# Head attention: scores from 32-row slices of unmasked keys, in segments of two query tiles

## Chip, cores and metric

One Trainium2 chip, all 8 of its cores. Each core gets one sequence of the batch of eight (512 tokens of 128 channels) and runs the whole network on it; the cores exchange nothing. The metric is device time in microseconds of the slowest core, 536.33 us before (median of 2 runs, 536.20 and 536.45).

## The reference, cut to what matters

Four layers, each an attention and a feed-forward part with a residual and a layer norm behind it. Three of the four attentions (layers 0, 1 and 3, "a0", "a1", "a3" here) have 16 heads of 8 channels; these three are what the change touches. Layer 2's attention has one head and is left as it is.

```python
# per head h: q, k, v are [512, 8]; layers 0 and 3 rotate q and k first
scores = einsum('bhqd,bhkd->bhqk', q, k) / sqrt(8)
# layer 0: no mask.  layer 1: / temperature + slope*(k-q), causal.  layer 3: causal
attn = softmax(scores, axis=-1)
out  = einsum('bhqk,bhkd->bhqd', attn, v)          # then @ W_out + bias, residual, layer norm
```

## The kernel before, in words

`attention_phase` is called once for each of a0, a1 and a3. P = 128 is a tile of tokens, NT = 4 tiles, HG = 4 heads make a group, NG = 4 groups, and a head takes R = 32 rows of a transposed tile. Those rows hold its 8 channels three times, as high and low parts, so that products of the rounded type fp32r come out nearly as exact as fp32, and behind them (from column SHIFT) a few rows for biases and for the row maximum that softmax subtracts.

**Setting up.** x is transposed, projected to q, k, v (in a0 and a1 a product of two rows, `ones_row` with the bias parts, adds the bias), rotated by VectorE and GpSimd, split in high and low parts, and then each group of four heads of q and of k is transposed by TensorE (PE) to `qT[g]` and the key bank, 128 rows of four heads. PE contracts over all 128 rows, so for one head the other three must be zero on one side: `k_maskT[g][:, j, :]` holds the keys of head j and zeros elsewhere. Four such copies of 128x512 per group are written, by ScalarE (`MASKS_HERE` of them, line 391), by VectorE in group 0 (line 556) and by GpSimd (line 465), with `head_mask` as the scale. `head_mask` is loaded by the last of the first DMAs, and VectorE's wait at the end of the opening block (line 2051, `wait_ge(loaded, 3 * 16)`) covers it.

**The loop.** It is written out by hand as a row of slots. A slot holds one *max unit* and, LAG slots behind it, one *exp unit*. A max unit (`max_unit`, products of line 255) computes scores with queries in the rows for one tile t of queries and as many heads as fit in a PSUM bank; under a causal mask only the keys 0 to (t+1)*128 are computed, and a second product (line 273: identity times a triangle of -1e30, 128x128, bf16) adds the mask on the diagonal block. VectorE takes the maximum of each row (line 575). When a group's units are done, VectorE writes the negated maximum as two parts into `q_cat` (lines 581 and 583, with drains around them), signals `shift_ready`, and PE transposes q once more, now with the shift (`into_turn`), which ScalarE copies to `q_shiftT` (line 427). An exp unit (`exp_unit`, also line 255, its masks line 294) computes the transposed scores with keys in the rows and the maximum subtracted within the product; ScalarE takes the exponential (line 435) to one of 16 slots of `probs`. Some slots later `times_v` (line 304) multiplies them with v, four heads side by side in the array, each on 32 columns of it, accumulating in bank ACC over the key tiles kt. At a group's end ScalarE copies ACC to `outT` (line 418), PE transposes it back, VectorE divides by the sum (lines 563 and 565).

A max unit may start when the bank of three units before is read (`max_done`), an exp unit when that of three before is (`exp_done`). In a0 each group has 16 units of one head and 512 columns, LAG = 20. In a1 and a3 units of tile 0 hold four heads, of tile 1 two, of tiles 2 and 3 one: 11 units per group, LAG = 14. Every score product but those of a0 is followed by a mask product.

**The end.** All four tiles of `heads` are transposed, copied (line 441), multiplied with w_out (line 366), added to the residual (line 595); then statistics and layer norm (lines 54 to 63, 600). `keep_clock_up` puts products of zeros (line 73) where PE would stand idle.

## Time and profile before

| | us |
|---|---|
| median of the timed runs | 536.33 |
| the profiled execution, whole | 529.51 |
| its span on the slowest core (core 5) | 528.0 |
| spans of the eight cores | 516.8 to 528.0 |
| mean granted TensorE clock of the cores | 0.954 to 0.974 |

The profile shows one execution on core 5. The span runs from the first to the last instruction; the execution's own time is 1.5 us more. Steps are worked out within this execution, and its time stands 6.8 us (1.3%) under the median of the timed runs. The head attentions take some 9.5 to 104 us (a0), 189 to 264 us (a1) and 365 to 443 us (a3) of the span. In the timeline a matmul's length is its latency, and two in a row overlap; the distance from one start to the next tells what it takes of PE.

### The profile page before, as it was taken

The numbers are of one execution on the slowest core, as the hardware profiler recorded it, in microseconds if no ns is written. First come the engines' busy times: TensorE is split into PE (matmuls) and PEld (weight loads), VectorE is DVE, ScalarE is ACT, GpSimd is POOL, SyncE is SP. The second block draws the span as 40 slices with busy tenths as digits, with TensorE's granted clock in tenths as the row PEclk, the third lists the DMA queues.
The fourth block names the chain that finished last, engine by engine and source line by source line (L and its number), as shares of the span: only waits on it lengthen the run. The fifth ranks groups of instructions, "written<-read, shape, count | busy, mean of one in ns | idle before, by whom it ended". The sixth has DMA issues, their size and how long they took to land. (4 is left out here: it accounts for less than half of the span.)

```text
span 528.0 us, 8596 instructions; the slowest of 8 cores (516.8 to 528.0 us)
## 1 busy us (share of the span) xinstructions
PE 458.9 (87%) x2392; PEld 285.5 (54%) x2392; DVE 309.2 (59%) x628; ACT 277.5 (53%) x503; POOL 168.4 (32%) x140
## 2 busy tenths in 40 slices
PE   5988998898899789999979879887999998769993
PEld 1554553364577546665547735554666554446662
DVE  3488771357999746754153225664675504684984
ACT  1175668277776326646455412361475563845761
POOL 3146000047699213600025000351370000432760
PEclk9799999978999989999999999899999999897997
DMA  4970000000000041000000011000700000000000
GB/s 114 241 248 1 1 2 1 1 1 2 1 1 0 1 153 66 2 1 2 1 0 1 0 35 42 2 1 17 302 1 2 1 1 0 1 2 0 2 1 21
DMA packets 6261, 16.80 MB, mean 32 GB/s; under 512 B 1956, under 2 KB 4656, under 8 KB 5576
## 3 DMA queue, kind: packets, MB, share of 16 engines
q1 hardware_dynamic: 6216, 16.25, 9.7%
q8 instruction: 22, 0.36, 0.3%
q14 instruction: 23, 0.19, 0.1%
HBM read 15.98 MB, written 0.26 MB: 31 GB/s over the span
## 5 line engine op out<-in xcount | busy, mean ns | idle before, releaser
L575 DVE TENSOR_REDUCE a_neg_max<-a_banks 128x1 f32<-128x512 f32 (+3 forms) x152 | 94.8, 658 | 40.0 <-PE a_banks L273 30.0
L435 ACT ACTIVATE a_probs<-a_banks 128x512 f32<-128x512 f32 (+1 forms) x152 | 81.8, 578 | 43.0 <-PE a_banks L294 30.4
L255 PE MATMUL a_banks<-a_k_maskT,a_qT 128*128 128x512 f32 (+3 forms) x192 | 71.1, 409 | 4.4 <-ACT a_qT L397 1.8
L255 PE MATMUL a_banks<-a_q_shiftT,a_k_maskT 128*128 128x512 f32 (+3 forms) x192 | 67.5, 398 | 0.8 <-ACT a_q_shiftT L427 0.7
L255 PEld LDWEIGHTS a_banks<-a_k_maskT,a_qT 128*128 128x128 f32 x192 | 36.5, 194 | 31.0 <-issue 30.0
L480 POOL TENSOR_TENSOR a_rstd<-a_var_eps,neg_half 128x4 f32<-128x4 f32 x3 | 3.1, 1038 | 146.7 <-DVE a_var_eps L63 146.7
L1494 POOL TENSOR_TENSOR m_hid_lo<-m_gelu,m_hid_hi 128x512 fp32r<-128x512 f32 x23 | 32.9, 1449 | 39.7 <-DVE m_hid_hi L1546 22.8
L255 PEld LDWEIGHTS a_banks<-a_q_shiftT,a_k_maskT 128*128 128x128 f32 x192 | 36.7, 195 | 10.3 <-issue 9.2
L304 PE MATMUL a_banks<-a_probs,v_heads 128*32 128x512 f32 (+3 forms) x384 | 40.1, 496 | 0.8 <-ACT a_outT L418 0.7
L73 PE MATMUL a_banks<-zeros 128*128 128x512 bf16 x144 | 36.8, 400 | 3.3 <-PEq L2029 3.3
L465 POOL TENSOR_SCALAR a_k_maskT<-a_kT,head_mask_sb 128x512 fp32r<-128x512 f32 x18 | 27.9, 1565 | 12.1 <-ACT a_kT L395 12.1
L971 POOL TENSOR_TENSOR m_up<-m_gate,m_up 128x512 f32<-128x512 f32 x21 | 29.0, 1384 | 8.0 <-ACT m_gate L952 8.0
L1467 ACT ACTIVATE m_gelu<-m_hid_bank,m_b_sb 128x512 f32<-128x512 f32 x32 | 21.7, 684 | 13.4 <-PE m_hid_bank L664 10.5
L963 POOL TENSOR_TENSOR m_w_lo<-weights,m_w_hi 128x384 fp32r<-128x384 f32 x20 | 25.1, 1262 | 11.4 <-ACT m_w_hi L903 11.4
L662 PE MATMUL m_out_bank<-m_hid_hi,m_w_hi 128*128 128x512 f32 x51 | 21.2, 416 | 8.5 <-POOL m_hid_lo L1494 3.8
L273 PE MATMUL a_banks<-mask_qk_sb,ident_b_sb 128*128 128x128 bf16 x128 | 28.5, 230 | 0.0
L294 PE MATMUL a_banks<-mask_kq_sb,ident_b_sb 128*128 128x128 bf16 x128 | 28.3, 230 | 0.0
L563 DVE RECIPROCAL a_r_sum<-a_banks 128x16 f32<-128x16 f32 x12 | 3.0, 254 | 40.7 <-PE a_banks L219 40.7
L73 PEld LDWEIGHTS a_banks<-zeros 128*128 128x128 bf16 x144 | 14.4, 102 | 18.2 <-issue 6.5
L1004 DVE TENSOR_TENSOR m_hid_lo<-m_up,m_hid_hi 128x512 fp32r<-128x512 f32 x22 | 23.7, 1087 | 0.9 <-ACT m_hid_hi L926 0.9
L391 ACT ACTIVATE a_k_maskT<-a_banks,head_mask_sb 128x512 fp32r<-128x512 f32 x24 | 15.5, 702 | 15.1 <-PE a_banks L219 15.1
L926 ACT ACTIVATE m_hid_hi<-m_up 128x512 fp32r<-128x512 f32 x22 | 13.9, 630 | 14.3 <-PE m_out_bank L664 13.0
(367 smaller groups left out, 1005.3 us busy)
## 6 DMA issues: line engine op xcount, KB each, us to landing
weights<-in_m_w SPq DMA_DIRECT2D x1, 4224.0 KB, 17.5
weights<-in_m_w SPq DMA_DIRECT2D x2, 2048.0 KB, 11.1
weights<-in_f_h SPq DMA_DIRECT2D x2, 1024.0 KB, 8.7
a_tables<-in_rope SPq DMA_DIRECT2D x2, 512.0 KB, 4.6
weights<-in_m_w SPq DMA_DIRECT2D x1, 960.0 KB, 4.6
a_w_qkv<-in_a_w_qkv SPq DMA_DIRECT2D x3, 192.0 KB, 3.8
a_tables_sb<-in_a_tables SPq DMA_DIRECT2D x1, 512.0 KB
weights<-in_f_gu SPq DMA_DIRECT2D x1, 512.0 KB, 4.5
```

What stands on the lines that cost most here:

```text
L73: nc.tensor.matmul(bank, const["zeros"][:, 0:P], const["zeros"][:, :], start=True, stop=True)
L255: return nc.tensor.matmul(out, lhs, rhs, start=True, stop=not causal)
L273: m = nc.tensor.matmul(bank[:, t * P:(t + 1) * P], ident_b[:, :], mask_qk[:, :], start=False, stop=True)
L294: m = nc.tensor.matmul(bank[:, 0:P], ident_b[:, :], mask_kq[:, :], start=False, stop=True)
L304: m = nc.tensor.matmul(banks[R * j:R * j + R, ACC, S - lens[kt]:S], v_heads[:, kt, g * HG + j, :], probs[:, (g * NU + u) % RING, i * lens[ ...
L435: nc.scalar.activation(probs[:, n % RING, 0:len(some) * lens[kt]], banks[:, st_bank[n], 0:len(some) * lens[kt]], ACT.Exp, scale=exp_scale) ...
L465: m = nc.gpsimd.tensor_scalar(k_maskT[g][:, j, :], kT[g][:, :], head_mask[:, j:j + 1], None, ALU.mult)
L575: V.tensor_reduce(neg_max[g % 2][:, t, some[0]:some[-1] + 1], banks[:, S1[n % 3], 0:len(some) * k_len[t]].rearrange("p (j k) -> p j k", j= ...
L963: nc.gpsimd.tensor_tensor(w_parts[1][:, k % WRING, :], raw[:, k, :], w_parts[0][:, k % WRING, :], ALU.subtract).then_inc(w_lo_pool, 1)
L971: nc.gpsimd.tensor_tensor(up[k % RING][:, :], gate[k % RING][:, :], up[k % RING][:, :], ALU.mult).then_inc(gated_done, 1)
L1004: V.tensor_tensor(hid[k % HRING][1][:, :], up[k % RING][:, :], hid[k % HRING][0][:, :], ALU.subtract).then_inc(hid_lo, 1)
L1494: nc.gpsimd.tensor_tensor(lo[:, :], gelu[i][:, :], hi[:, :], ALU.subtract).then_inc(lo_by_pool, 1)
```

## The change

- The masked copies of k are gone, and `head_mask`, its DMA and `mask_kq` with them. A score product now contracts over the 32 rows of its head alone: `kT[g][rows_of(j)]` against `qT[g][rows_of(j)]`, with `tile_position=(R*j, 0)`. The mask products stay products over all 128 rows.
- A group is two *segments* of two query tiles, t0 = 0 and 2. A max fill is one head: in a0 one query tile of 512 keys; in a causal phase tiles 0 and 1 together (128 and 256 keys) or one of tiles 2 and 3. An exp fill is one head with two key tiles: 256 and 256 queries in a0; in a causal phase 256 and 128 for t0 = 0, then 256 and 256 (no masks: `on_diagonal` is false), then 256 and 128.
- There are 64 fills of each kind in a0 and 48 in a1 and a3, LAG is 12 everywhere, and exp fills take the heads in the order 2, 3, 0, 1.
- VectorE writes each maximum straight into `q_cat` (one reduction per tile and head; k_cat holds -1 against it), and PE transposes the two tiles of a segment two slots after its last max fill.
- The output of the last group goes out in two pieces, and the rows' last part (transposes, w_out, residual, statistics) in two halves, with three products of zeros in place of five at both places.
- The opening block waits for two DMAs (x and the identity).

```diff
-                for i, j in enumerate(some):
-                    at = i * k_len[t]
-                    bank = banks[:, S1[n % 3], at:at + k_len[t]]
-                    m = scores(bank, j, False, g, qT[g], slice(t * P, (t + 1) * P), slice(0, k_len[t]))
+                for t, at, keys in max_fills(t0)[f]:
+                    m = nc.tensor.matmul(banks[:, S1[n % 3], at:at + keys], qT[g][rows_of(j), t * P:(t + 1) * P],
+                                         kT[g][rows_of(j), 0:keys], start=True, stop=not causal,
+                                         tile_position=(R * j, 0))
                     if causal:
-                        m = nc.tensor.matmul(bank[:, t * P:(t + 1) * P], ident_b[:, :], mask_qk[:, :],
+                        last = at + keys
+                        m = nc.tensor.matmul(banks[:, S1[n % 3], last - P:last], ident_b[:, :], mask_qk[:, :],
                                              start=False, stop=True)
...
+                masked = on_diagonal(i, f)
+                for kt, at, col in exp_fills(t0)[f]:
+                    width = queries(t0, col)
+                    m = nc.tensor.matmul(banks[:, ST[n % 3], at:at + width], kT[g][rows_of(j), kt * P:(kt + 1) * P],
+                                         q_shiftT[g][rows_of(j), col:col + width], start=True,
+                                         stop=not masked, tile_position=(R * j, 0))
+                    if masked:
+                        m = nc.tensor.matmul(banks[:, ST[n % 3], at:at + P], mask_qk[:, :], ident_b[:, :], start=False,
+                                             stop=True)
...
-                act.wait_ge(kT_psum, g + 1)
-                for j in range(MASKS_HERE[g]):
-                    m = nc.scalar.activation(k_maskT[g][:, j, :], banks[:, K_BANK[g], :], ACT.Copy,
-                                             scale=head_mask[:, j:j + 1])
-                m.then_inc(some_masked, 1)
...
-            for g in range(1, NG):
-                pool.wait_ge(kT_ready, g)
-                for j in range(MASKS_HERE[g], HG):
-                    m = nc.gpsimd.tensor_scalar(k_maskT[g][:, j, :], kT[g][:, :], head_mask[:, j:j + 1], None, ALU.mult)
-                m.then_inc(k_masked, 1)
...
-            dve.wait_ge(k_copy_psum, 1)
-            for j in range(MASKS_HERE[0], HG):
-                m = V.tensor_scalar(k_maskT[0][:, j, :], banks[:, K_COPY_BANK, :], head_mask[:, j:j + 1], None, ALU.mult)
-            m.then_inc(k_masked, 1)
+            dve.wait_ge(kT_psum, 1)
+            V.tensor_copy(kT[0][:, :], banks[:, K_BANK[0], :]).then_inc(first_kT_ready, 1)
...
+                for t, at, keys in max_fills(t0)[f]:
+                    m = V.tensor_reduce(q_cat[:, t, g * HG + j, SHIFT:SHIFT + 1], banks[:, S1[n % 3], at:at + keys], AX.X,
+                                        ALU.max)
+                m.then_inc(max_done, 1)
...
-                if u == NU - 1:
-                    dve.drain()
-                    shift = q_cat[:, :, heads_of(g), SHIFT:SHIFT + 2]
-                    V.tensor_copy(shift[:, :, :, 0].bitcast(F32R), neg_max[g % 2][:, :, :])
-                    dve.drain()
-                    V.tensor_tensor(shift[:, :, :, 1], neg_max[g % 2][:, :, :], shift[:, :, :, 0],
-                                    ALU.subtract).then_inc(shift_ready, 1)
...
-                dve.wait_ge(loaded, 3 * 16)
+                dve.wait_ge(loaded, 2 * 16)
```

In a1's loop, PE before: score products (line 255) and masks (273 and 294), all over 128 rows, here four heads of tile 0 and two of tile 1 beside exp units.

```order
L255 MATMUL a_banks<-a_k_maskT,a_qT 128x128
L273 MATMUL a_banks<-mask_qk_sb,ident_b_sb 128x128
L255 MATMUL a_banks<-a_k_maskT,a_qT 128x128
L273 MATMUL a_banks<-mask_qk_sb,ident_b_sb 128x128
L255 MATMUL a_banks<-a_q_shiftT,a_k_maskT 128x256
L294 MATMUL a_banks<-mask_kq_sb,ident_b_sb 128x128
L255 MATMUL a_banks<-a_q_shiftT,a_k_maskT 128x256
L294 MATMUL a_banks<-mask_kq_sb,ident_b_sb 128x128
```

The same loop of a1 on PE in the changed kernel, where lines 279 and 302 are products over 32 rows, 284 and 306 over 128, and 323 is the product with v:

```order
L279 MATMUL a_banks<-a_kT,a_qT 128x384
L284 MATMUL a_banks<-mask_qk_sb,ident_b_sb 128x128
L302 MATMUL a_banks<-a_q_shiftT,a_kT 128x256 x2
L323 MATMUL a_banks<-a_probs,v_heads 32x256 x4
L323 MATMUL a_banks<-a_probs,v_heads 32x128 x4
L279 MATMUL a_banks<-a_kT,a_qT 128x512
L284 MATMUL a_banks<-mask_qk_sb,ident_b_sb 128x128
L302 MATMUL a_banks<-a_q_shiftT,a_kT 128x256
L306 MATMUL a_banks<-ident_b_sb,mask_qk_sb 128x128
L302 MATMUL a_banks<-a_q_shiftT,a_kT 128x128
L306 MATMUL a_banks<-ident_b_sb,mask_qk_sb 128x128
```

Masks keep their number and their place behind a score product; what stands ahead of each of them is now a product over 32 rows. The exp fills of the middle kind (`x2`) have none.

In a0's loop, PE before: every product with a score in it is over 128 rows and 512 columns.

```order
L255 MATMUL a_banks<-a_q_shiftT,a_k_maskT 128x512
L255 MATMUL a_banks<-a_k_maskT,a_qT 128x512
L255 MATMUL a_banks<-a_q_shiftT,a_k_maskT 128x512
L255 MATMUL a_banks<-a_k_maskT,a_qT 128x512
L255 MATMUL a_banks<-a_q_shiftT,a_k_maskT 128x512
```

In the changed kernel that stretch of PE's queue in a0 reads so, with a transpose of two tiles (line 234) for a segment's shift within it:

```order
L279 MATMUL a_banks<-a_kT,a_qT 128x512
L302 MATMUL a_banks<-a_q_shiftT,a_kT 128x256 x2
L279 MATMUL a_banks<-a_kT,a_qT 128x512
L234 MATMUL a_banks<-ident_sb,q_cat 128x128 x2
L302 MATMUL a_banks<-a_q_shiftT,a_kT 128x256 x2
L323 MATMUL a_banks<-a_probs,v_heads 32x256 x8
```

The exp product of 512 columns became two of 256, and neighbouring score products lie on different rows (head j and head j+2).

## Rows read from the trace of the kernel before

**Rows 1.** The page: busy time, share of the span and instructions of each engine.

```profile
PE 458.9 (87%) x2392; PEld 285.5 (54%) x2392; DVE 309.2 (59%) x628; ACT 277.5 (53%) x503; POOL 168.4 (32%) x140
```

**Rows 2.** Windows in a0 and a1: length, busy PE, PEld, DVE, ACT, POOL, clock.

```profile
29.00:96.00 67.00, 59.44 (x311) 30.25 (x312) 43.22 (x78) 45.91 (x88) 14.71 (x13) 1.00 0.11 37
204.00:240.00 36.00, 34.67 (x269) 23.34 (x267) 24.60 (x46) 21.59 (x40) 11.63 (x9) 1.00 0.01 2
```

**Rows 3.** Timeline of PE in a1's loop: start, length, line, out<-in.

```profile
216.53 0.48 PE L255 MATMUL a_banks<-a_k_maskT,a_qT 128*128 128x512 f32 x1
216.86 0.23 PE L273 MATMUL a_banks<-mask_qk_sb,ident_b_sb 128*128 128x128 bf16 x1
...
219.65 0.31 PE L255 MATMUL a_banks<-a_k_maskT,a_qT 128*128 128x128 f32 x1
219.80 0.23 PE L273 MATMUL a_banks<-mask_qk_sb,ident_b_sb 128*128 128x128 bf16 x1
219.84 0.31 PE L255 MATMUL a_banks<-a_k_maskT,a_qT 128*128 128x128 f32 x1
...
237.02 0.23 PE L294 MATMUL a_banks<-mask_kq_sb,ident_b_sb 128*128 128x128 bf16 x1
237.18 0.85 PE L304 MATMUL a_banks<-a_probs,v_heads 128*32 128x384 f32 x8
```

**Rows 4.** Timeline of PE in layer 0's experts: products over 8 rows among full ones.

```profile
151.67 0.40 PE L664 MATMUL m_out_bank<-m_hid_hi,m_w_lo 128*128 128x512 f32 x1
152.00 0.50 PE L851 MATMUL m_c_bank<-m_coefT_hi,m_pick 8*128 8x512 f32 x1
152.34 0.38 PE L851 MATMUL m_c_bank<-m_coefT_lo,m_pick 8*128 8x512 f32 x1
152.66 0.50 PE L662 MATMUL m_g_bank<-m_xT_hi,m_w_hi 128*128 128x512 f32 x1
153.00 0.39 PE L663 MATMUL m_g_bank<-m_xT_lo,m_w_hi 128*128 128x512 f32 x1
153.23 0.40 PE L664 MATMUL m_g_bank<-m_xT_hi,m_w_lo 128*128 128x512 f32 x1
```

**Rows 5.** Timeline of PE in a0's projection: a bias product over 2 rows.

```profile
19.45 0.49 PE L319 MATMUL a_banks<-a_w_qkv,a_xT 128*128 128x128 f32 x2
19.87 0.32 PE L322 MATMUL a_banks<-a_b_parts,ones_row 2*128 2x128 f32 x1
20.12 0.49 PE L319 MATMUL a_banks<-a_w_qkv,a_xT 128*128 128x128 f32 x2
```

**Rows 6.** Windows of 1 us around those products; the clock stands behind POOL.

```profile
22.00:23.00 1.00, 1.00 (x3) 0.41 (x4) 1.00 (x4) 0.59 (x1) 0.00 (x0) 0.50 0.71 203
...
195.00:196.00 1.00, 1.00 (x6) 0.74 (x5) 1.00 (x4) 0.22 (x2) 0.29 (x2) 1.00 0.98 410
196.00:197.00 1.00, 1.00 (x4) 0.66 (x5) 0.01 (x1) 0.00 (x0) 0.00 (x0) 0.52 0.99 410
```

**Rows 7.** Timeline in a0: maxima on VectorE; PE at points four slots apart.

```profile
33.08 6.88 DVE L575 TENSOR_REDUCE a_neg_max<-a_banks 128x1 f32<-128x512 f32 x11 [0.34 <-PE a_banks L255]
...
54.93 0.50 PE L255 MATMUL a_banks<-a_k_maskT,a_qT 128*128 128x512 f32 x1
...
58.00 0.50 PE L255 MATMUL a_banks<-a_k_maskT,a_qT 128*128 128x512 f32 x1
```

**Rows 8.** Waits of PE in a0's loop: us in total, times, longest.

```profile
PE a_banks L219 <- DVE q_cat L583: 3.5, 4, 1.1
```

**Rows 9.** The opening: VectorE's first work behind the block, and head_mask's DMA.

```profile
9.56 0.87 DVE L487 BATCH_NORM_STATS2 a_stats<-x_sb 128x6 f32<-128x128 f32 x4 [5.26 <-PEq L2029]
...
head_mask_sb<-in_head_mask SPq DMA_DIRECT2D x1, 2.0 KB, 4.3
```

**Rows 10.** Timeline of PE: the first max unit of a0 and what it waited for.

```profile
29.08 0.92 PE L255 MATMUL a_banks<-a_k_maskT,a_qT 128*128 128x512 f32 x3 [0.59 <-ACT a_qT L397]
```

**Rows 11.** Timeline of VectorE at a3's end: adding the residual to four tiles.

```profile
438.08 0.96 DVE L595 TENSOR_TENSOR a_qk_rot<-a_banks,a_x_plus_bias 128x128 f32<-128x128 f32 x4 [2.19 <-PE a_banks L366]
```

341 lines of the change are left out of this document (185 added, 156 removed).

## The prediction

> **What bounds the kernel now.** I read the page first: PE is busy for 87% of the span, VectorE for 59%, ScalarE for 53% [rows 1]. A share over the whole says little of one stage, so the second view was the windows over the loops. In a causal loop PE is busy in 34.67 of 36 us beside 24.60 of VectorE and 21.59 of ScalarE; in a0's loop in 59.44 of 67 beside 43 and 46 [rows 2]. So PE bounds the causal phases and, less tightly, a0. Whatever the change adds to PE in a1 and a3 lands on the time nearly in full; what it takes from VectorE, ScalarE and GpSimd (the masked copies) counts only where PE waits for it. The third view was the timeline of PE, for the distance from one start to the next. A score product of 512 columns takes 0.33 us ahead of its mask, one of 128 columns 0.15, the mask itself 0.04 [rows 3]. So a pair of score and mask takes 0.19 us at 128 columns and 0.37 at 512; 256 and 384 lie between, 0.25 and 0.31 by the columns. The last view was a search for what the new products are: products over few rows among full ones.
>
> **What a change of row count costs.** Two places have it. Among products of 512 columns, whose step is 0.23 us (153.00 to 153.23), the step ahead of the one over 8 rows is 0.33, that one's own is 0.34, the one before the way back has 0.32, the first full one again 0.34 [rows 4]: four steps are 1.33 us in place of 0.92, so two changes cost 0.41. The reader should see two parts in each: about 0.1 us until the old product is through, and 0.11 us because the new weights are not loaded under it. In the bias chain two full products and one over 2 rows, all of 128 columns, take 0.67 us (19.45 to 20.12), the one over 2 rows 0.25 of them [rows 5]. A mask product followed by a product with v, which also divides the array another way, takes 0.16 us, where one followed by its like takes 0.04 [rows 3]. The page "TensorEngine Tiling (Array Packing)" of the Trainium skill, Key Properties, has it that changing the tiling mode, and not merely the tile, drains TensorE; by that rule each change would cost here what rows 4 show, and it speaks against a mask of 128 rows behind each score of 32.
>
> **The change, part by part.**
>
> Causal pairs. A score over 32 rows of N columns, between two full products, takes N/2.4 ns plus 0.02 (0.23 less 512/2.4) plus the two parts of rows 4, 0.11 and 0.09: N/2.4 ns + 0.22 us. At 128 columns that is 0.27, and the row has 0.25 [rows 5]. Its mask takes the 0.16 of rows 3, as what follows has other rows. The pair takes 0.43 us at 128, 0.49 at 256, 0.54 at 384 and 0.59 at 512 columns, against 0.19, 0.25, 0.31 and 0.37: 0.23 us more each. One causal phase has 64 max pairs, 16 of each width: 16 x 0.93, some +15 us. Of exp fills, 32 have a pair of 256 and one of 128 columns, 32 x 0.92 = 29.4 us; the 16 middle ones have two products of 256 columns without a mask, 0.24 + 0.22 each, 7.4 us. Before, the exp pairs took 16 x 1.12 = 17.9 us. That is +19 us, together +34. Against it: 12 stretches of products with v per phase instead of 16, and their entry is in the mask's 0.16 now (16 x 0.12 = -2 us); the end of the loop, where four middle fills follow each other, -1; PE's waits for GpSimd's copies and for VectorE at group ends, -2; some 10 transposing sets stand between a mask and a score and take the change that I charged to the mask for less, -1.5. I take +27.5 us per phase, +55 for a1 and a3. Nothing hides it: VectorE needs 16 reductions per group instead of 11 but stays under 8 us per group, where PE now has some 20. The bounds: if the next weights slip in under the wait, a pair costs 0.12 more (half), 14 us per phase; if the mask's own load and the wait add up further, 0.30, 38 us per phase.
>
> Clock. Behind both bias chains the granted clock fell from 1.00 to 0.50, from 2.4 to 1.2 GHz, while PE had worked through short products with changes between them (22.00 in a0; 196.00 in a1) [rows 6]. The t0 = 0 slots of a causal loop look like that for four slots at a time: pairs of 128 and 256 columns, each with two changes. I expect the clock to fall there in most groups and to come back; 8 such places at about 1 us of columns done at half speed is +8 us (0 if it holds; rival 2 if it stays down).
>
> a0. No masks, so changes only around the products with v (as before) and around the transposes. LAG falls from 20 to 12: 8 slots of both kinds more, 8 of each kind alone fewer. Slots of both kinds take 3.07/4 = 0.77 us by PE, slots of maxima alone 0.62 by VectorE (6.88 us for 11, less the last one's length of 0.69, over 10) [rows 7], and slots of exponentials alone about 0.6, an estimate from ScalarE's 45.91 us in the window: 8 x (0.77 - 0.62 - 0.60) = -3.6. The waits of 3.5 us for the shift [rows 8] mostly go, since the transpose comes two slots behind the last maximum, -3. About 16 transposing sets between scores add 0.2 us each, +3. Neighbouring scores lie on other rows and may overlap; the trace has no such pair. Without an overlap two products of 256 for one of 512 cost +1; with a full one the slot goes down to VectorE's 0.62 to 0.68 and 52 slots give -5. I take -2.4, in the middle: a0 -6, from -2 to -10. (The page "TensorE: Matmul & The Clock Gate" of the Trainium skill, Part 3, says that products on distinct row groups run at once, starting some 4 ns apart. By it a0 would be at the -10 end.)
>
> Opening. VectorE stands 5.26 us until the block's end, at 9.56; head_mask, the last DMA, takes 4.3 us to land [rows 9]. Without it the block waits for x and the identity, which were issued first, and for fills that end near 5.2. The chain of the first layer norm starts almost 4 us earlier, but the parameters of a0, issued ahead of head_mask, land at nearly the same time as it; the transposes and the projection come behind them. -3.7 us, between -1 and -4.
>
> Setting up. The masked copies leave; the path is k and q transposed, then one copy each. PE waited 0.59 us for qT [rows 10] and makes four transposes less in front (0.5 us): -1.1 per phase, -3.3. More can't come, as six products of zeros stand there anyway.
>
> The end of each phase. Half of the rows' work is done ahead of the last half: half of the residual additions (0.96 us for four tiles [rows 11]), as much of statistics and copies, two transposes twice, and four products of zeros fewer: some 2.2 us per phase, -6.6 in all, between -3 and -8.
>
> Sum: 55 + 8 - 6 - 3.7 - 3.3 - 6.6 = +43.4 us. The profiled execution would go from 529.5 to 573; the median of the timed runs stands 6.8 us above it, so 536.3 + 43.4 = 580.
>
> **The rivals.**
>
> 1. The change of row count is nearly free here, and the kernel is faster. For it: weights for other rows could be loaded under a running product, and the products of rows 4 and 5 may have been late for another reason (in rows 4 a wait for the coefficients). Against it: the bias chain has no wait within it and shows the same. At no cost per pair, the two causal phases would gain their waits, 3 us each, and the sum is -19.6 - 6 = -26: 510 us. It decides from a price per pair: 256 pairs make up the 26 us at 0.10 us each, so below about 0.06 it is faster by over 2%, up to 0.14 within 2%.
>
> 2. The clock stays at half through most of the causal loops. For it: rows 6, and that products over 32 rows do a quarter of the work of the ones before. Against it: the masks, transposes and products with v are full ones, and zeros of full height brought the clock back after some 3 us in both places. The columns of one phase (40,960 of scores, 16,384 of masks, and 20,480 for the products with v, four passes by four heads at once) take 32 us at 2.4 GHz and 65 at 1.2: +65 for two phases in place of the 8, 637 us; with half of it, 608.
>
> 3. Half the price: 0.12 us per pair, 14 us per phase, no fall of the clock: 536.3 + 28 - 19.6 = 545, within 2%.
>
> **How the numbers follow.** My forecast with its own range of 560 to 600 has 0.55, rival 2 in whole or part (above 600) 0.17, rival 3 and what lies between it and the forecast 0.18, rival 1 0.10. A measurement tells about 2% from no change, which is 525.6 to 547.1. Of rival 3's share a little over half is within it: faster 0.09, same 0.12, slower 0.79. The range of 546 to 612 leaves out about 0.1 below and 0.1 above.
>
> **What would show it.** In a causal loop the pair's period in PE's timeline: 0.59 us at 512 columns (0.37 would be rival 1, 0.48 rival 3), with the mask 0.43 us behind the score and the next score 0.16 behind the mask. The a1 and a3 phases should each be 27 to 32 us longer, PE busy throughout, VectorE and ScalarE waiting for it more. The granted clock in the t0 = 0 slots shows dips of a few us; a mean clock under 0.85 would be rival 2. VectorE's first work behind the opening at 5.6 to 6 us. In a0 the period of four slots between 2.6 and 3.1 us. I am wrong if the pair's period is not what rows 4 and 5 say, above all if the mask does not wait for the score over 32 rows.

## The result, and the profile after

The changed kernel takes 676.61 us (median of 11 runs, 672.61 to 687.68) against 536.3 for the kernel before: a ratio of 1.279, 95% interval 1.273 to 1.285. The forecast was 580 us, with a range to 612: the side was right, the time was 97 us too low. The profiled execution took 678.92 us, its span 677.4, so within the profiles the change costs 149.4 us of span; by the medians it is 140, as the profiled execution of before was 6.8 us quicker than its median and that of the changed kernel 2.3 slower. Some executions ran with the cores of one die at a lower clock and took longer, so for e9, e10 and e15 to e17 the times below are those of the undisturbed executions alone (for e15 to e17 there is only one such of the kernel before, 538.75 us).

The page of the changed kernel, against [rows 1]: busy time by engine, and the granted clock in 40 slices.

```profile
PE 619.0 (91%) x2752; PEld 362.0 (53%) x2752; DVE 310.3 (46%) x647; ACT 272.1 (40%) x505; POOL 139.8 (21%) x121
...
PEclk9755556889997555555579999987555555697998
```

VectorE and ScalarE do nearly the same work as before and GpSimd less; PE has 160 us more. The clock line is the one to read: three stretches of 5, and they are the three head attentions. The mean clock of the cores fell from 0.954-0.974 to 0.725-0.758.

Windows of 10 us of the changed kernel in a1's loop (and the shorter ones in which the clock fell), against the second row of [rows 2]; the clock is the figure behind POOL's.

```profile
217.00:222.00 5.00, 5.00 (x23) 2.73 (x21) 2.02 (x7) 2.24 (x5) 3.17 (x3) 1.00 0.00 0
...
223.00:224.00 1.00, 1.00 (x5) 0.56 (x3) 0.19 (x1) 0.90 (x2) 0.00 (x0) 0.76 0.00 0
224.00:225.00 1.00, 1.00 (x3) 0.39 (x2) 0.72 (x2) 0.00 (x0) 0.00 (x0) 0.50 0.00 0
...
240.00:250.00 10.00, 10.00 (x45) 5.83 (x46) 3.29 (x8) 4.14 (x8) 0.00 (x0) 0.50 0.01 2
250.00:260.00 10.00, 10.00 (x41) 4.92 (x36) 2.77 (x4) 1.80 (x4) 0.00 (x0) 0.50 0.00 0
```

PE is busy for 10.00 of 10 us, and the clock is still 0.50, that is 1.2 GHz. It fell some 5 us into the loop and stayed there until the loop's end; in a0 it fell between 25 and 26 us and in a3 near 466. So it was on all eight cores in a1, where the fall came 5 us into the loop on two cores and 12 on the six others; in a0 one core of the eight (core 4) had some 20 us at 1.00 from about 65 us on, and its loop took 77.3 us where the others took 87.7 to 90.5. A busy PE is thus no sign of a warm one (of a clock at its upper level, 2.4 GHz).

How long the loops last: the instructions of one line with the start of the first and of the last. First the max scores (L279), then the products with v (L323), of a1 and of a3.

```profile
L279 PE MATMUL a_banks<-a_kT,a_qT x64: 322/578/792, 218.1 to 318.7; 32*128 32x128 f32 x16, 32*128 32x256 f32 x16, 32*128 32x384 f32 x16, 32*128 32x512 f32 x16
L323 PE MATMUL a_banks<-a_probs,v_heads x192: 421/634/636, 248.9 to 343.8; 128*32 128x256 f32 x128, 128*32 128x128 f32 x64
...
L279 PE MATMUL a_banks<-a_kT,a_qT x64: 321/577/792, 461.0 to 561.9; 32*128 32x128 f32 x16, 32*128 32x256 f32 x16, 32*128 32x384 f32 x16, 32*128 32x512 f32 x16
L323 PE MATMUL a_banks<-a_probs,v_heads x192: 421/634/636, 492.1 to 587.0; 128*32 128x256 f32 x128, 128*32 128x128 f32 x64
```

From the first max score to the last product with v, a1's loop takes 343.8 - 218.1 = 125.7 us and a3's 126.0; the same view of before gives 56.1 for each (202.6 to 258.7, 377.1 to 433.2). a0's went from 64.8 (29.1 to 93.9) to 90.5 (21.9 to 112.4). So the loops have 25.7 + 69.6 + 69.9 = 165.2 us more, and all that lies around them 15.8 less: 7.2 before a0's first score, 3.0 from a0's loop to a1's, 1.2 from a1's to a3's, 4.4 behind a3's. 165.2 - 15.8 is the 149.4.

Timeline of PE in a1, before the clock fell and after it, against [rows 3].

```profile
219.01 0.32 PE L279 MATMUL a_banks<-a_kT,a_qT 32*128 32x128 f32 x1
219.26 0.23 PE L284 MATMUL a_banks<-mask_qk_sb,ident_b_sb 128*128 128x128 bf16 x1
219.42 0.38 PE L279 MATMUL a_banks<-a_kT,a_qT 32*128 32x256 f32 x1
219.73 0.23 PE L284 MATMUL a_banks<-mask_qk_sb,ident_b_sb 128*128 128x128 bf16 x1
219.89 0.32 PE L279 MATMUL a_banks<-a_kT,a_qT 32*128 32x128 f32 x1
...
221.67 0.44 PE L279 MATMUL a_banks<-a_kT,a_qT 32*128 32x384 f32 x1
222.04 0.23 PE L284 MATMUL a_banks<-mask_qk_sb,ident_b_sb 128*128 128x128 bf16 x1
...
254.93 0.79 PE L279 MATMUL a_banks<-a_kT,a_qT 32*128 32x512 f32 x1
255.66 0.29 PE L284 MATMUL a_banks<-mask_qk_sb,ident_b_sb 128*128 128x128 bf16 x1
255.87 0.58 PE L302 MATMUL a_banks<-a_q_shiftT,a_kT 32*128 32x256 f32 x1
256.38 0.29 PE L306 MATMUL a_banks<-ident_b_sb,mask_qk_sb 128*128 128x128 bf16 x1
256.60 0.47 PE L302 MATMUL a_banks<-a_q_shiftT,a_kT 32*128 32x128 f32 x1
257.00 0.29 PE L306 MATMUL a_banks<-ident_b_sb,mask_qk_sb 128*128 128x128 bf16 x1
257.22 0.79 PE L279 MATMUL a_banks<-a_kT,a_qT 32*128 32x512 f32 x1
```

At the full clock a pair of 128 columns takes 0.25 + 0.16 = 0.41 us and one of 256 takes 0.47 (forecast 0.43 and 0.49); in one of 384 the mask starts 0.37 us behind the score, which with the same 0.16 is 0.53 (forecast 0.54). At the half clock the three pairs of a slot (512, 256 and 128 columns) take 257.22 - 254.93 = 2.29 us, where at the full clock they would take 0.57 + 0.47 + 0.41 = 1.45 (the 0.57 is the forecast's 0.59 less the 0.02 by which the others came out cheaper). Of the 0.84 more, (896 + 384) columns at half speed are 0.53, and the six changes of tiling take the remaining 0.3. These do not share it evenly. With the columns taken out (N/2.4 or N/1.2 ns), the step from a score to its mask is 0.20 us at the full clock (0.25 less 0.05) and 0.30 at the half one (0.73 less 0.43, 0.51 less 0.21, 0.40 less 0.11), while the step from a mask to the next score is 0.11 at both (0.16 less 0.05, 0.21 to 0.22 less 0.11).

Timeline of PE in a0: products over different row groups start together.

```profile
40.31 0.79 PE L279 MATMUL a_banks<-a_kT,a_qT 32*128 32x512 f32 x1
40.32 0.57 PE L302 MATMUL a_banks<-a_q_shiftT,a_kT 32*128 32x256 f32 x1
40.32 0.79 PE L279 MATMUL a_banks<-a_kT,a_qT 32*128 32x512 f32 x1
40.33 0.99 PE L302 MATMUL a_banks<-a_q_shiftT,a_kT 32*128 32x256 f32 x4
...
44.77 0.79 PE L279 MATMUL a_banks<-a_kT,a_qT 32*128 32x512 f32 x1
```

Four slots take 44.77 - 40.31 = 4.46 us at the half clock, against 3.07 at the full one [rows 7]; 0.52 of the 4.46 is a wait of PE for VectorE's maxima.

### The profile page after: what moved, and what is told of

The parts are those of the page before. It is cut to its first block and busy times, and to the rows that moved or that the text cites. A ratio compares the mean times of both kernels' runs of the same rounds, so it can differ in the third digit from the quotient of the medians.

```text
span 677.4 us, 9366 instructions; the slowest of 8 cores (662.8 to 677.4 us)
## 1 busy us (share of the span) xinstructions
PE 619.0 (91%) x2752; PEld 362.0 (53%) x2752; DVE 310.3 (46%) x647; ACT 272.1 (40%) x505; POOL 139.8 (21%) x121
## 5 line engine op out<-in xcount | busy, mean ns | idle before, releaser
L610 DVE TENSOR_REDUCE q_cat<-a_banks 128x1 f32<-128x512 f32 (+2 forms) x192 | 99.9, 554 | 180.6 <-PE a_banks L284 145.4
L302 PE MATMUL a_banks<-a_q_shiftT,a_kT 32*128 32x256 f32 x320 | 121.7, 499 | 2.7 <-ACT a_probs L477 2.6
L279 PE MATMUL a_banks<-a_kT,a_qT 32*128 32x512 f32 (+2 forms) x192 | 108.5, 646 | 5.5 <-DVE q_cat L610 5.4
L302 PEld LDWEIGHTS a_banks<-a_q_shiftT,a_kT 32*128 32x128 f32 x320 | 72.1, 299 | 32.7 <-issue 17.5
L323 PE MATMUL a_banks<-a_probs,v_heads 128*32 128x256 f32 (+1 forms) x640 | 70.6, 592 | 0.3 <-ACT a_probs L477 0.3
L279 PEld LDWEIGHTS a_banks<-a_kT,a_qT 32*128 32x128 f32 x192 | 48.0, 272 | 40.8 <-issue 32.2
L323 PEld LDWEIGHTS a_banks<-a_probs,v_heads 128*32 128x32 f32 x640 | 23.9, 159 | 26.4 <-issue 24.8
L306 PE MATMUL a_banks<-ident_b_sb,mask_qk_sb 128*128 128x128 bf16 x128 | 36.7, 287 | 0.0
L600 DVE RECIPROCAL a_r_sum<-a_banks 128x16 f32<-128x16 f32 (+1 forms) x15 | 3.5, 233 | 64.1 <-PE a_banks L234 64.1
L234 PE MATMUL a_banks<-ident_sb,q_cat 128*128 128x128 f32 x96 | 26.0, 394 | 0.6 <-DVE q_cat L610 0.6
L306 PEld LDWEIGHTS a_banks<-ident_b_sb,mask_qk_sb 128*128 128x128 bf16 x128 | 13.4, 105 | 21.9 <-issue 14.4
```

The lines of the kernel that those rows point to most:

```text
L234: m = nc.tensor.transpose(by_tile(bank)[:, t, :], tile, ident[:, :])
L279: m = nc.tensor.matmul(banks[:, S1[n % 3], at:at + keys], qT[g][rows_of(j), t * P:(t + 1) * P], kT[g][rows_of(j), 0:keys], start=True, sto ...
L302: m = nc.tensor.matmul(banks[:, ST[n % 3], at:at + width], kT[g][rows_of(j), kt * P:(kt + 1) * P], q_shiftT[g][rows_of(j), col:col + width ...
L306: m = nc.tensor.matmul(banks[:, ST[n % 3], at:at + P], mask_qk[:, :], ident_b[:, :], start=False, stop=True)
L323: m = nc.tensor.matmul(banks[R * j:R * j + R, ACC, col:col + queries(t0, col)], v_heads[:, kt, g * HG + j, :], probs[:, slot, at:at + quer ...
L610: m = V.tensor_reduce(q_cat[:, t, g * HG + j, SHIFT:SHIFT + 1], banks[:, S1[n % 3], at:at + keys], AX.X, ALU.max)
```

## The experiments

Times are medians; "before" is the kernel before on the same chip, run beside it. Loop lengths are the distance from the first max score to the last product with v in the profile, on its slowest core, and the clock is that core's. I began with two theories: R, that products over 32 rows by themselves lower the clock, and G, that the gaps at changes of tiling do. Behind the first four runs I held Theory A, that the clock goes by how much of the array is at work, so that scores over 32 rows and gaps both lower it.

| run | us (before) | loops a0 / a1 / a3, us | granted clock in a0 / a1 |
|---|---|---|---|
| before | 536.3 | 64.8 / 56.1 / 56.1 | 1.00 / 1.00 |
| after | 676.6 (536.3) | 90.5 / 125.7 / 126.0 | 0.50 / 0.50 |
| e3_full | 532.5 (539.3) | 62.6 / 60.8 / 61.6 | 1.00, but 0.50 for 3 us / 1.00, but 0.50 from 207 to 217 us |
| e2_rows32_a0 | 554.7 (539.3) | 90.7 / 56.1 / 56.1 | 0.50 / 1.00 |
| e10_rows64_a0 | 542.7 (536.8) | 71.8 / 56.1 / 63.0 | 0.50 at times up to 52 us and from 88 to 92, else 1.00 / 1.00 |
| e6_rows64 | 674.0 (530.4) | 69.8 / 128.4 / 129.0 | 0.50, from 55 us on 1.00 / 0.50 |
| e4_change | 647.4 (539.3) | 66.3 / 116.8 / 116.1 | 1.00, but 0.50 for 6 us / 1.00, from 235 us on 0.50 |
| e5_control | 550.9 (539.3) | 64.8 / 61.7 / 70.7 | 1.00 / 1.00 |
| e12_change_half | 586.0 (536.8) | 71.8 / 78.2 / 78.1 | 0.81 / 1.00, last 20 us 0.50 |
| e7_nomask | 540.1 (530.4) | 88.3 / 56.5 / 56.2 | 0.50 / 1.00, then 0.50 |
| e17_half_masks | 610.3 (538.8) | 85.9 / 91.2 / 90.6 | 0.50 / 0.50 |
| e8_fill | 718.9 (530.4) | 88.3 / 148.4 / 145.3 | 0.50 / 0.50, with 1.00 twice before 238 us |
| e9_rows32_a0_fill | 653.3 (530.4) | 196.9 / 56.1 / 56.1 | 0.50 / 1.00 |
| e15_rows32_a0_new | 559.6 (538.8) | 89.8 / 60.9 / 63.2 | 0.50 / 1.00, but 0.50 from 235 to 245 us |
| e16_rows32_causal | 666.3 (538.8) | 64.1 / 126.8 / 128.0 | 1.00 / 0.50 |
| e11_opening | 534.6 (536.8) | 64.8 / 56.0 / 63.0 | 1.00 / 1.00 |
| e13_full_bias | 530.1 (536.8) | 63.0 / 60.8 / 63.1 | 1.00, but 0.50 for 3 us / 1.00, but 0.50 from 201 to 211 us |

**e3_full: everything but the rows.** The changed order, segments, masks and opening, with scores over all 128 rows of masked copies of k.

```
-    banks[...], qT[g][rows_of(j), ...], kT[g][rows_of(j), 0:keys], ..., tile_position=(R * j, 0)
+    banks[...], qT[g][:, ...], k_maskT[g][:, j, 0:keys], ...
```

> The changed kernel with its segments, fills, order and halves kept, but each score product over all 128 rows again, with masked copies of k as before (made by ScalarE, VectorE and GpSimd; two q_shiftT buffers instead of four for room; head_mask loaded third of the first DMAs). It has no tiling change between score and mask and no product over 32 rows. Both theories (R and G): the clock is back at 1.0 in all three loops and the time is that of before or up to 20 us less, 515 to 537 us. If the segments and the new order are a part of the 140 us, it is over 560 us.

532.47 us, ratio 0.988 (0.970 to 1.005), as expected; over the whole kernel the new order and segments cost nothing, so the whole loss lies in the scores over 32 rows and what they bring. The causal loops by themselves are 4.7 and 5.5 us longer than before, and the clock is not 1.00 in all of them, as had been expected: in a1 it is 0.50 for 10 us (207 to 217), behind 4 us in which PE stood idle for 1.5. The shorter opening and ends pay for that. In the changed kernel the fall is another: PE was busy for the whole of the 5 us ahead of it.

**e2_rows32_a0: the rows alone, where there are no masks.** The kernel before, with 32 rows in a0.

```
+    rows = slice(R * j, R * (j + 1))
+    k, q = k_maskT[g][rows, j, k_at], q_src[rows, q_at]
+    return nc.tensor.matmul(out, lhs, rhs, start=True, stop=True, tile_position=(R * j, 0))
```

> The kernel before, with the score products of a0 alone cut to the 32 rows of their head (same masked copies, same order, same banks; a1 and a3 untouched). No masks stand in a0, so the tiling changes only around the products with v and the transposes. Theory R (products over 32 rows by themselves lower the granted clock): the clock is 0.5 in most of a0's loop (it was 1.00), the loop of 67 us grows by 10 to 20 us, the whole to 547 to 557 us. Theory G (the gaps at tiling changes lower it): a0's clock stays at 1.00 and the whole within 530 to 541 us.

554.7 us, 1.03 (1.013 to 1.047). Window of a0's loop; the clock is 0.50 in it and in every one like it up to 110 us:

```profile
70.00:80.00 10.00, 9.14 (x35) 3.09 (x34) 5.41 (x13) 4.79 (x10) 0.00 (x0) 0.50 0.00 0
```

The loop takes 90.7 us and the time is what Theory R gave (547 to 557). No mask stands in a0. So scores over 32 rows can take the clock down without the pairs. Three of the eight cores (2, 3 and 7) had some 15 us at 1.00 within the loop, with the same code. The products with v already divided the array another way in a0 before, and there the clock was 1.00 [rows 2].

**e4_change and e5_control: changes of tiling alone.** The kernel before, all scores over 128 rows, with a product of zeros of 128 columns between each masked score and its mask in a1 and a3: over 32 rows in e4, over 128 rows in the control.

```
+    nc.tensor.matmul(bank[:, t * P:(t + 1) * P], const["zeros"][0:32, 0:P], const["zeros"][0:32, 0:P],
+                     start=False, stop=False, tile_position=(0, 0))
```

> The kernel before with a product of zeros over 32 rows and 128 columns (bf16, it adds 0) between each score and its mask in a1 and a3: 256 of them, each with two tiling changes, while every score product stays over 128 rows. Theory R: the clock stays near 1.0, and each costs about 0.3 us, so +77 us, 600 to 630 us. Theory G: the clock falls to 0.5 in a1 and a3 and the time is over 680 us. If the change of tiling is nearly free it is that of the control with 128 rows, under 565 us.

> As e4_change, but the product of zeros is over 128 rows: no tiling change, the same columns. Both theories: 256 products of 128 columns at 0.055 to 0.1 us, +14 to +26 us, 548 to 565 us, clock 1.0. The difference to e4_change over 512 is the price of one tiling change at an unchanged clock: 0.12 to 0.2 us expected by the trace of before.

647.4 us (1.202, 1.175 to 1.230) against 550.9. Windows of e4 in a1's loop, then the same places of e5:

```profile
220.00:230.00 10.00, 10.00 (x57) 4.99 (x57) 4.82 (x9) 3.89 (x8) 2.16 (x2) 1.00 0.00 0
230.00:240.00 10.00, 10.00 (x59) 5.47 (x58) 2.63 (x4) 2.71 (x5) 0.00 (x0) 0.84 0.01 2
240.00:250.00 10.00, 10.00 (x44) 4.26 (x43) 2.37 (x5) 3.05 (x6) 0.00 (x0) 0.50 0.00 0
```

```profile
220.00:230.00 10.00, 10.00 (x103) 7.16 (x101) 4.92 (x10) 4.62 (x8) 0.00 (x0) 1.00 0.01 2
240.00:250.00 10.00, 10.00 (x88) 5.62 (x80) 5.16 (x9) 5.33 (x10) 0.00 (x0) 1.00 0.01 2
```

The scores here are full, and the clock still falls, some 30 us into the loop. With the same zeros over 128 rows it doesn't. Neither theory had that: R had put e4 at 600 to 630 us with the clock up, G at over 680 with it down from the start. R as a rule on the scores alone had to be widened: the changes are a second cause. Core 0 of the same execution kept the clock up in a1's loop, from 210 us to its end:

```profile
240.00:250.00 10.00, 10.00 (x68) 5.91 (x67) 3.85 (x10) 3.27 (x6) 0.00 (x0) 1.00 0.01 2
```

Its loop took 85.7 us, that of the seven others 113.0 to 116.8. So one code is split here into its two prices: 29.6 us over the 56.1 of before for the 128 inserted products at the full clock (0.23 each), and 27 to 31 us more for the clock. While the clock is up, the inserted product shows its price:

```profile
222.11 0.47 PE L255 MATMUL a_banks<-a_q_shiftT,a_k_maskT 128*128 128x512 f32 x1
222.52 0.23 PE L296 MATMUL a_banks<-zeros 32*128 32x128 bf16 x1
222.68 0.23 PE L298 MATMUL a_banks<-mask_kq_sb,ident_b_sb 128*128 128x128 bf16 x1
222.71 0.48 PE L255 MATMUL a_banks<-a_k_maskT,a_qT 128*128 128x512 f32 x1
```

0.60 us for the group, against 0.37 for the pair of 512 columns [rows 3]: 0.23 more. That is the figure of the prediction, but here the columns of the zeros are in it, 0.04 us by e5 (5.6 us for 128 of them), so two changes are 0.19.

**e12_change_half: half as many changes.** e4 with its zeros on the exponential side alone.

> e4_change (all scores over 128 rows, a product of zeros over 32 rows put between each masked score and its mask in a1 and a3; 647.4 us) with those zeros on the exponential side alone: 64 per phase instead of 128. At a warm clock each costs 0.23 us: 128 x 0.23 = 29, so 566 us. Theory (what lowers the clock is how much of the time goes in changes of the array's division, so half as many leave it up): 1.00 in the loops of a1 and a3, 560 to 575 us. Rival (any such product between full ones brings the clock down as in e4, 52 us over its warm price there): 0.50 in most of both loops, 590 to 620 us.

586.0 us, between the two. The clock of a1 and a3 stayed at 1.00 for the first 50 to 60 us and was at 0.50 for the last 20, where exponential fills stand alone:

```profile
260.00:270.00 10.00, 9.90 (x68) 5.57 (x60) 4.16 (x9) 5.33 (x10) 0.00 (x0) 1.00 0.00 1
270.00:280.00 10.00, 10.00 (x52) 3.94 (x51) 0.00 (x0) 3.97 (x7) 0.00 (x0) 0.60 0.01 2
280.00:290.00 10.00, 10.00 (x44) 4.76 (x47) 0.32 (x2) 3.15 (x6) 0.00 (x0) 0.50 0.00 0
```

In that last stretch every score has its change, as in e4. So it is not the presence of such products that brings the clock down but, it seems, how much of a stretch goes in changes; the rival (any such product does it, 0.50 in most of both loops) does not hold. Even in the last stretch it is no rule without exception: on cores 0, 2 and 7 the clock stayed at 1.00 to the end of a1's loop, which took 70.5 us. The time was 11 us above the upper end of what the theory gave, since it had not reckoned with this stretch. a0 is longer than in e4 with the same code (71.8 us against 66.3); the core shown has a clock of 0.81 there, and core 2, at 1.00 in most of it, has a loop of 66.3, so this is the core and not the edit.

**e6_rows64 and e10_rows64_a0: rows again.** e3_full with scores over the half of the rows that holds the head, and the kernel before with the same in a0 alone.

> As e3_full, but each score product contracts over the 64 rows in which its head lies (32 of its own, 32 zeros of the masked copy) in the tiling 64x128. The tiling changes are those of the changed kernel in number; only the rows at work double. Theory A, which I hold now (the granted clock follows how much of the array works over a stretch, rows as well as columns, so few rows and gaps both lower it): the clock is higher than in the changed kernel, above 0.6 in a causal loop, time 590 to 650 us. Rival (any product in another tiling counts as idle, or only the gaps count): clock 0.5 throughout, within 10 us of the changed kernel's 677.

> The kernel before, with the scores of a0 alone over 64 rows, the half that holds the head, instead of 128. With 32 rows (e2_rows32_a0) a0's loop ran at a granted clock of 0.50 and the kernel took 554.7 us. In e6_rows64 a0 came back to 1.00 from 55 us on. Theory (the fewer rows a product covers, the less it does to keep the clock up, and 64 are enough in a0): a granted clock of 1.00 in most of a0's loop and 536 to 546 us. Rival (what lowers the clock in a0 is that scores and products with v divide the array in different ways, whatever the number of rows; e6 came back for its other order): 0.50 in the loop and 550 to 557 us.

In a0, 64 rows let the clock come back: e6 has 0.50 up to 50 us, e10 0.62 from 40 to 50, and both have 1.00 from 60 to 80, with a loop of 70 to 72 us instead of 90. That bears Theory A out for a0, and against e10's rival (any other division of the array beside the products with v). e10's profile in the slots that were at 0.50 with 32 rows:

```profile
40.00:50.00 10.00, 8.29 (x24) 5.28 (x23) 8.79 (x16) 3.69 (x7) 8.42 (x9) 0.62 0.00 1
...
70.00:80.00 10.00, 8.71 (x51) 3.55 (x49) 7.95 (x15) 7.03 (x14) 0.00 (x0) 1.00 0.01 2
```

But the whole of e6 took 674.0 us, 1.27 (1.256 to 1.285), where A expected 590 to 650 and its rival, the clock at 0.50 throughout, within 10 us of 677: a1's and a3's loops stayed at 0.50 and are as long as with 32 rows (128.4 and 129.0). With the masks in place, and a change of tiling at each, 64 rows are no better than 32 there. This is the miss that showed that the changes carry the causal phases.

**e7_nomask: no masks at all.** The changed kernel without the mask products (so the causal mask is left out of the output).

```
-    if masked:
-        m = nc.tensor.matmul(banks[:, ST[n % 3], at:at + P], mask_qk[:, :], ident_b[:, :], start=False, stop=True)
```

> The changed kernel with all mask products of a1 and a3 left out (so those two phases attend to keys that they should not; the columns of scores are the same). No tiling change stands between scores, and scores of different heads can overlap. Theory A: few rows alone keep the clock at 0.5 in a1 and a3 as they do in a0, and the time is 560 to 600 us. Rival G (only the gaps at tiling changes lower it): clock 1.0 in a1 and a3, and the time is 520 to 550 us.

540.1 us, 1.018 (1.008 to 1.028). The clock went by Theory A in a1 (1.00 for the first 12 us and 0.50 for the rest), and the time by neither: A had put it at 560 to 600, and G, which had 520 to 550, wanted the clock up. The loop takes 56.5 us, as long as before at the full clock with masks. The reason is seen in the next run. In a3 the clock was at 0.50 for some 30 us and came back to 1.00 behind it, as it did on all eight cores between 420 and 435: without masks, scores over 32 rows do not hold it down to the end.

**e17_half_masks: half of the masks.** The changed kernel with masks on heads 0 and 2 of each group alone (the others' scores stay unmasked).

```
-    if causal:
+    if causal and j % 2 == 0:
```

> The changed kernel with masks on heads 0 and 2 of each group alone (so the output is another): 64 masks per phase instead of 128, each with its two changes of tiling. All masks: 676.6 us; none (e7_nomask): 540.1. Theory 1 (scores over 32 rows and changes together hold the clock at half, and half the changes still do): 0.50 in both causal loops, and more than the middle of the two, 608 us: 615 to 650. Theory 2 (a smooth cost per pair, 0.53 us): 600 to 612. Theory 3 (half as many changes let the clock go back, as e12_change_half had 1.00 in most of its loops): 570 to 595.

610.34 us against 538.75 is 71.6 us over before, 608 on the scale of the others. The loops of 91.2 and 90.6 us lie in the middle of 56.5 and 125.7. Its timeline of PE has masked and unmasked slots beside each other:

```profile
261.80 0.58 PE L302 MATMUL a_banks<-a_q_shiftT,a_kT 32*128 32x256 f32 x1
262.31 0.29 PE L306 MATMUL a_banks<-ident_b_sb,mask_qk_sb 128*128 128x128 bf16 x1
262.53 0.47 PE L302 MATMUL a_banks<-a_q_shiftT,a_kT 32*128 32x128 f32 x1
262.93 0.29 PE L306 MATMUL a_banks<-ident_b_sb,mask_qk_sb 128*128 128x128 bf16 x1
263.15 0.79 PE L279 MATMUL a_banks<-a_kT,a_qT 32*128 32x512 f32 x1
263.15 0.68 PE L302 MATMUL a_banks<-a_q_shiftT,a_kT 32*128 32x256 f32 x2
263.87 1.94 PE L323 MATMUL a_banks<-a_probs,v_heads 128*32 128x256 f32 x16
```

The unmasked slot (scores of 512, 256 and 128 columns) takes 263.87 - 263.15 = 0.72 us: the max score and the exponential ones start at the same moment, on two row groups. The same slot with its three masks takes 2.29 us in the changed kernel. A mask between two scores costs 1.57/3 = 0.52 us at the half clock. Of the 1.57, the masks' own columns are 3 x 0.107 = 0.32, five of the six changes at 0.20 (the mean of the 0.30 and 0.11 above) are 1.0 (one per slot stays, at the products with v), and the rest of 0.25 is the overlap of the scores, which the masks take away. 128 masks at 0.52 are 67 us, and a1's loop is 125.7 - 56.5 = 69.2 longer with masks than without. The clock followed Theory 1, the sum Theory 2: both loops were at 0.50 but for their first few us.

**e8_fill and e9_rows32_a0_fill: full products as a remedy.** Behind each mask of the changed kernel, and behind each score of e2, a product of zeros over 128 rows with as many columns as the score.

```
+    m = nc.tensor.matmul(banks[:, S1[n % 3], at:last], const["zeros"][:, 0:P], const["zeros"][:, 0:keys],
+                         start=False, stop=True)
```

> The changed kernel with one more product behind each mask in a1 and a3: zeros over all 128 rows and as many columns as the score had, accumulated on it (adds 0). No further tiling change. Theory A: the clock returns to 1.0 in a1 and a3; a phase then takes its time at full clock, some 57 + 28 us, and 20 us for the zeros, about 105 us against 123 now, so 635 to 655 us although work is added. If the clock does not return, the zeros cost 34 us a phase and it is 735 to 755 us.

> As e2_rows32_a0 (32-row score products in a0 alone), with a product of zeros over 128 rows and 512 columns accumulated on each of the 128 score products of a0. Theory A: the clock in a0's loop is 1.0 (0.5 in e2). The zeros cost 128 x 0.23 = 29 us and two tiling changes each some 26 us, from a loop at full clock of some 67 us: the loop is some 120 us, the whole 585 to 600 us. If the clock stays at 0.5 the loop is over 160 us, the whole over 630 us.

718.9 us, 1.355 (1.349 to 1.361), and 653.3. e8's causal loops ran at 0.50 for all but their first 15 to 20 us: the fall came later than in the changed kernel (16 us into a1's loop on seven of the cores, for 5 or 12), but it came. e9's a0 was at 0.50 from 35 us to its end, in a loop of 196.9 us; each slot there has 512 full columns for 512 over 32 rows:

```profile
80.00:90.00 10.00, 10.00 (x22) 2.62 (x21) 2.56 (x5) 1.79 (x3) 0.00 (x0) 0.50 0.00 0
```

So Theory A in the form "enough full work brings the clock back" falls for as many full columns as these. In e9 the zeros add changes of tiling of their own beside columns, and the two are not parted; in e8 they stand behind a full mask and add columns alone. Whether products of real data would do more than these of zeros was not tested.

**e15_rows32_a0_new and e16_rows32_causal: the shares.** e3_full with 32 rows in a0 alone, and in a1 and a3 alone.

> e3_full (the changed kernel's order with every score over 128 rows; 532.5 us) with the scores of a0 alone over 32 rows. It measures a0's share of the changed kernel's 676.6 us. Theory (each of the two causes acts in its own phases, and what they cost adds up): a0's loop at a granted clock of 0.50, 1.00 in a1 and a3, and 545 to 555 us, as e2_rows32_a0 was 18 us over before. Rival (a clock that fell in a0 is also lower in the later phases, so the shares don't add up): over 565 us, with 0.50 in a1's loop too.

> e3_full with the scores of a1 and a3 over 32 rows and a0's over 128: the other share. Theory (the shares add up): 676.6 - 18 = 655 to 662 us, a1 and a3 at 0.50, a0 at 1.00. Rival (part of the fall in the causal phases comes from a0 having run at half before them): under 640 us, with some of a1's loop at 1.00.

559.6 and 666.3 us beside 538.75 for the kernel before, 21 and 128 us over. Both stand a little above what was expected (545 to 555, and 655 to 662). The two together are 149 us, beside 140 for the changed kernel, with a single execution of before under them. The loops are surer: a0's 89.8 beside 90.5 in the changed kernel, the causal ones 126.8 and 128.0 beside 125.7 and 126.0, and a1's in e15 is 60.9, as in e3_full, with the same 10 us at 0.50 near its start. A clock that fell in a0 has no hold on a1.

**e11_opening: the load order alone.** The kernel before with head_mask third instead of last.

> The kernel before, with head_mask loaded third (ahead of nothing that the opening block waits for) as in the changed kernel, which started VectorE's first layer norm 2.9 us earlier. Theory (the opening's head start reaches the end): 2 to 3.5 us less, 533 us. Rival (the parameters of a0 land when they did, and PE's first projection stands where it stood): within 1 us of before, 536 us.

534.57 us (seven runs, 531.97 to 560.4) against 536.76 (534.89 to 541.22): -2.2, within what these runs scatter. In the profile VectorE's first work starts at 7.56 us and not at 9.56. a0's first score starts at 27.2 us and not at 29.1 on the cores shown, but the cores of one execution differ by some 4 us there (25.9 to 29.1 before, 22.9 to 27.2 here); the median of the eight is 2.0 us earlier. So the head start reaches a0; that it reaches the end is not proved by the median time.

**e13_full_bias: full rows in the bias chain too.** e3_full with the bias products over 128 rows, of which 126 are zeros.

```
-    const["ones_row"] = sb("ones_row", [2, P], F32R)
+    const["ones_row"] = sb("ones_row", [P, P], F32R)
```

> e3_full (the changed kernel's order, segments and masks with every score over 128 rows; 532.5 us, 0.988 of before) with its bias products over 128 rows too, 126 of them zeros, in place of 2 rows. It takes the changes of tiling out of the bias chains. Theory (the clock's fall behind each bias chain comes from those changes): no granted clock of 0.50 behind the chains, and 525 to 530 us, 0.975 to 0.99 of before. Rival (the clock falls there because PE idles and then works through short products, not because of the rows): the same dips and 530 to 535 us.

530.06 us (six runs, 529.82 to 531.72), ratio 0.989 (0.986 to 0.992): 1.1% faster than before, less than the 2% that count as a change here, but the only interval here that lies below 1 as a whole. The clock behind a0's bias chain is 1.00 now, where it was 0.50 [rows 6]. That fall had not been one of every core: it is there on four of eight before and on three of eight in e3_full, and on none here. The clock falls once later, as it does in e3_full too, in the first scores after PE had been idle in half of 22 to 26 us (core 2):

```profile
22.00:23.00 1.00, 0.46 (x3) 0.00 (x0) 0.84 (x2) 1.00 (x3) 0.63 (x1) 1.00 0.34 101
...
27.00:28.00 1.00, 1.00 (x7) 1.00 (x6) 0.55 (x1) 0.21 (x1) 0.00 (x0) 0.50 0.44 135
28.00:29.00 1.00, 1.00 (x5) 0.90 (x4) 0.00 (x0) 1.00 (x3) 0.00 (x0) 0.50 1.23 406
```

How much of the 1.1% is the bias rows' and how much e3_full's (0.970 to 1.005) stays open, as the intervals overlap.

## Why the prediction was right or wrong

**What bounds the kernel: right.** PE bounds the causal loops and is now busy in 125.12 of the 126 us of a3's; VectorE and ScalarE have slack, as forecast.

**The price of a pair at the full clock: right.** 0.41, 0.47 and 0.53 us at 128, 256 and 384 columns, against 0.43, 0.49 and 0.54; mask to next score 0.16, as taken from [rows 3]. e4's two changes are 0.19. The Trainium skill's rule that a change of tiling mode drains TensorE ("TensorEngine Tiling (Array Packing)", Key Properties) agrees with these rows. Rivals 1 and 3 are out.

**Clock, +8 us: the step that failed.** I expected dips in the slots with short products, which full masks, transposes and products with v would undo. The trace has 0.50 from 5 us into each causal loop to its end, and in all but the first 4 us of a0's. The two causal loops grew by 139.5 us where the terms for them, 55 and 8, gave 63. Rival 2, with 0.17, was the right mechanism, and still too cheap; its sign, a mean clock under 0.85, is there (0.725 to 0.758). It priced the columns, +65 in place of the 8, for 637 us (its half is 604 by that sum, not 608). What it left out: the loops grew by 139.5 where 55 + 65 gives 120, so 19.5 more, and the step from a score to its mask is 0.10 us dearer at the half clock, which for the 256 pairs of both phases is some 26 us; the first 5 us of each loop, still at the full clock, make it less. And it left a0 alone, which is the next point. Against it I had set that zeros of full height brought the clock back within some 3 us behind the bias chains. That was read from a stretch with nothing but full products; e8 and e9 show that full products mixed in between the others bring nothing back. The fall behind the bias chains was itself a thin premise: in the trace of before it is on four of eight cores in a0 and on two in a1.

**Which of its causes.** e2 shows that scores over 32 rows do it alone in a0, e10 that 64 rows let it come back. e4, against e5, shows that closely set changes of tiling do it alone in a1 and a3, and e6 that with them 64 rows are no better than 32. e7, without masks, has the clock down in all of a1's loop but its first 12 us and in some 30 us of a3's, so the 32 rows do it there too, if not to the end. In the causal loops of the changed kernel both are at work. By which rule the chip decides is not settled by these runs: with one code, one core of eight in e4 and three in e12 kept the full clock through a1's loop, and three in e2 had it for a part of a0's. In the changed kernel's causal loops none did.

**a0, -6 us: wrong in sign.** The loop grew by 25.7 us. At the full clock the term would have been about right: e3_full, with the same order and no overlap, has a loop 2.2 us shorter, where the parts without overlap gave -2.6 (-3.6 - 3 + 3 + 1; the middle of +1 and -5 is -2, not -2.4). The overlap of neighbouring scores, which I took half for want of a row, is there in full (starts within 0.02 us; the rule of the Trainium skill's "TensorE: Matmul & The Clock Gate", Part 3, that the prediction cited agrees with these rows), but at 1.2 GHz four slots take 4.46 us and not 2.6 to 3.1. Not one of the rivals let the clock fall in a0: I had tied the fall to pairs and short products, and a0 has neither. The waits for the shift did go (3.5 us before, 0.6 now), but 5.4 us of waits for VectorE's maxima came in their place (0.8 before). -6 to +25.7 is 32 us of the miss.

**Lost overlap.** The prediction counted overlap in a0 alone. e17 shows that it would exist in the causal loops too, 0.25 us per slot at the half clock, and that the mask behind each score denies it. With neither masks nor their changes, and with overlap, e7's loops at mostly the half clock are as short as the loops before at the full one. The 0.25 is what the sum above leaves over, not a time read by itself. This is no term of the forecast that missed, but it tells where the gain of scores over 32 rows went.

**Opening, -3.7, and setting up.** VectorE starts at 6.70 us, 2.9 earlier (the forecast had 5.6 to 6). The first score of a0 starts 7.2 us earlier on the core shown, where the two terms gave 4.8, but the slowest core is an outlier there: over the eight cores it starts at 25.9 to 29.1 before (median 27.2) and at 21.9 to 26.0 now (23.0), which is 4.2 earlier. In e3_full, which keeps the masked copies, the median is 24.5, so the opening gave 2.7 and the copies that left 1.5, for 3.7 and 1.1.

**Between and behind the loops: right in sum.** 3.0 + 1.2 + 4.4 = 8.6 us less, against 2.2 for setting up a1 and a3 and 6.6 for the ends of the phases, 8.8. By place it was 3.3, 3.3 and 2.2 that were forecast, so the second and the third miss by 2 us each way, and that the sum agrees so closely is luck.

The sum then reads: rival 2's 636.7 (536.3 + 55 + 65 - 6 - 13.6), + 31.7 for a0, + 19.5 in the causal loops beyond the 55 and the 65, - 2.2 for what came out better outside the loops (15.8 against 13.6): 685.7, which is 536.3 + 149.4 in the measure of the profiled spans, and 677 in that of the medians, which stand 9 us less apart.

## What to carry to other kernels

Before a tuned loop is moved to products over fewer rows, or gets a change of tiling beside each product, ask what the granted clock will do, and give the case in which it stays at half in every loop concerned a price of its own, the changes' own lengthening included: here the price of the changes that could be read beforehand was 55 of the 165 us that the loops gained, and most of the rest was the clock. The row-group overlap is worth having only where the products of different row groups stand next to each other; one full product between each two takes all of it. A single loop without masks (a0) was a cheap test of the first cause, and would have been the run to make first.

## What the hardware showed that I had not expected

- PE can be busy in 10.00 of 10 us for 120 us with a granted clock of 0.50.
- A change of tiling has two prices. Columns taken out, from a mask over 128 rows to a score over 32 it costs 0.11 us at either clock (219.26 to 219.42, 255.66 to 255.87); from the score to the mask 0.20 at the full clock and 0.30 at the half one.
- One code can run at either clock: a1's loop of e4 took 85.7 us at 1.00 on one core and 113.0 to 116.8 with most of it at 0.50 on the seven others, in one execution.
- Two loops of the same length by opposite ways: 56.1 us at 1.00 with full scores and masks, 56.5 mostly at 0.50 with overlapping scores over 32 rows and none (e7).
- In several runs one core or die has a granted clock of 0.81 over long stretches, which is neither of the two levels (a0's loop in e12, a3's in e5, e10, e11, e13 and e15, which the table shows longer than their like): in e15 from 400 to 490 us, where a pair of 256 columns takes 0.28 us (430.43 to 430.71), for 0.25 at the full clock. It is no mixture of the two levels: in e12's a0 on the core at 0.81, six score products of 512 columns in a row start 0.26 or 0.27 us apart (59.71 to 61.29), each alike, where core 2 at 1.00 has 0.22 or 0.23 (56.70 to 57.61).
